# Grouped-query attention: trial maxima over two PSUM banks at a time

**Profiler page.** How to read it: one execution, slowest core, us unless ns; L and a number is a source line. 1 busy time by engine, 2 the same in 40 slices (tenths; PEclk the granted TensorE clock), 3 DMA queues, 4 the chain that set the end, 5 groups by cost and what they waited for, 6 DMA issues and landing times. The chain is left out here.

```text
span 2568.4 us, 37780 instructions
## 1 busy us (share of the span) xinstructions
PE 2060.1 (80%) x13460; PEld 1314.3 (51%) x13460; DVE 1312.2 (51%) x2586; ACT 977.4 (38%) x1579; POOL 637.5 (25%) x497
## 2 busy tenths in 40 slices
PE   5786876788477758599899999989999998946646
PEld 2453554455255543248474664847466484724434
DVE  7445643566044443681836548184654818425332
ACT  3542554354233332342524334253433425312112
POOL 5111221122033330240705124070522407002110
PEclk9888988999688888799999999999999999975556
DMA  4678465875510004100000000000000000000000
GB/s 125 132 141 158 86 124 113 152 124 106 129 33 8 4 13 152 45 14 14 15 26 16 26 16 6 20 16 26 16 26 16 2 24 15 0 25 6 10 27 19
DMA packets 78024, 130.19 MB, mean 51 GB/s; under 512 B 11348, under 2 KB 70369, under 8 KB 77155
## 3 DMA queue, kind: packets, MB, share of 16 engines
q1 hardware_dynamic: 74756, 121.94, 21.5%
q10 hardware_dynamic: 3168, 6.88, 0.7%
HBM read 105.98 MB, written 22.82 MB: 50 GB/s over the span
## 5 line engine op out<-in xcount | busy, mean ns | idle before, releaser
L1127 POOL TENSOR_TENSOR gqa_by_cos<-gqa_normed,gqa_cos 128x416 f32<-128x416 f32 (+1 forms) x144 | 193.2, 1342 | 692.8 <-DVE gqa_normed L1377 692.8
L1387 DVE TENSOR_TENSOR gqa_by_sin<-gqa_normed,gqa_sin 64x416 f32<-64x416 f32 (+2 forms) x288 | 293.5, 1019 | 6.9
L1219 PE MATMUL gqa_big_ps<-gqa_weights_ctxT,gqa_weights_wk 128*128 128x416 f32 (+1 forms) x520 | 217.2, 541 | 42.3 <-DVE gqa_normed L1377 31.5
L1193 ACT ACTIVATE gqa_prob<-gqa_big_ps 128x1024 f32<-128x1024 f32 x112 | 114.6, 1024 | 306.0 <-PE gqa_big_ps L1285 306.0
L1280 PE MATMUL gqa_big_ps<-gqa_q,gqa_k 128*128 128x256 f32 (+1 forms) x896 | 230.9, 380 | 0.0
L1293 PEld LDWEIGHTS gqa_pv_ps<-gqa_v,gqa_prob 128*128 128x128 f32 (+1 forms) x1792 | 216.3, 191 | 18.3 <-issue 3.5
L1293 PE MATMUL gqa_pv_ps<-gqa_v,gqa_prob 128*128 128x129 f32 (+1 forms) x1792 | 219.3, 275 | 0.0
L1248 PE MATMUL gqa_pv_ps<-gqa_weights_wv,gqa_weights_ctxT 128*128 128x512 f32 x448 | 214.4, 610 | 0.0
L1130 POOL TENSOR_TENSOR gqa_k<-gqa_by_cos,gqa_by_sin 128x416 f32<-128x416 f32 (+1 forms) x128 | 159.1, 1243 | 67.3 <-DVE gqa_by_sin L1387 67.3
L1280 PEld LDWEIGHTS gqa_big_ps<-gqa_q,gqa_k 128*128 128x128 f32 (+1 forms) x896 | 155.9, 183 | 33.7
L1219 PEld LDWEIGHTS gqa_big_ps<-gqa_weights_ctxT,gqa_weights_wk 128*128 128x128 f32 x520 | 92.8, 193 | 147.8 <-DVE gqa_normed L1377 73.7
(11 more groups left out here) (383 smaller groups left out, 3598.1 us busy)
## 6 DMA issues: line engine op xcount, KB each, us to landing
cross_k_stack<-cross_k_spread SPq DMA_DIRECT2D x32, 672.0 KB, 14.4
cross_k_stack<-cross_k_spread SPq DMA_DIRECT2D x32, 528.8 KB, 11.0
gqa_weights_ctxT<-in_ctxT SPq DMA_DIRECT2D x7, 1601.0 KB, 6.4
cross_k_spread<-cross_k_parts SPq DMA_DIRECT2D x24, 448.0 KB, 17.3
cross_k_spread<-cross_k_parts SPq DMA_DIRECT2D x24, 352.5 KB, 2.8
gqa_pos<-in_pos SPq DMA_DIRECT2D x10, 800.5 KB, 4.1
gated_weights_wqk<-in_ctxT SPq DMA_DIRECT2D x4, 1601.0 KB, 10.9
cross_ctxT<-in_ctxT SPq DMA_DIRECT2D x4, 1601.0 KB, 21.3
```

The costliest lines, as they stand in the source:

```text
L1127: g.tensor_tensor(view(by_cos[:, n % 2, :]), view(normed[:, n % 2, :]), table(cos), ALU.mult).then_inc(by_cos_done.sem, 1)
L1193: a.activation(prob[0:n, j % 2, :, :], big_ps[0:n, both:both + 2, :].rearrange("p c (i k) -> p (c i) k", i=4), ACT.Exp).then_inc(prob_done ...
L1219: mm = pe.matmul(big_ps[:, n % 3, 0:hi - lo], wk[:, m, g * D:(g + 1) * D], ctxT[:, m, lo:hi], start=(m == 0), stop=(m == CH - 1))
L1387: last = v.tensor_tensor(view(by_sin[:, n % 2, :])[dst], view(now)[src], table(sin[src, :]), ALU.mult)
```

**Old kernel.**

| | us |
|---|---|
| median of 3 runs | 2557.23 |
| the profiled execution | 2570.09 |
| its span | 2568.4 |
| PE busy | 2060.1 (80%) |
| DVE busy | 1312.2 (51%) |
| ACT busy | 977.4 (38%) |
| L1396 trial maxima, DVE, 256 instructions | 131.2 busy, 22.3 idle before them |
| L1248 value products, PE, 448 instructions | 214.4 busy |

**Reference program.**

```python
def _L1_xattn_ref(draft_hidden, context_hidden, Wq, Wk, Wv, Wo, ...):
    q = (draft_hidden @ Wq.T).reshape(bsz, draft_len, H, HD)
    q = _rms_norm(q, q_norm_w).transpose(0, 2, 1, 3)
    kv_in = jnp.concatenate([context_hidden, draft_hidden], axis=1)
    k = (kv_in @ Wk.T).reshape(bsz, total_len, KVH, HD)
    v = (kv_in @ Wv.T).reshape(bsz, total_len, KVH, HD).transpose(0, 2, 1, 3)
    k = _rms_norm(k, k_norm_w).transpose(0, 2, 1, 3)
    q = _rope(q, draft_position_ids)
    k = _rope(k, full_position_ids)
    k = jnp.repeat(k, N_REP, axis=1)
    v = jnp.repeat(v, N_REP, axis=1)
    scores = jnp.einsum('bhqd,bhkd->bhqk', q, k) * SCALE
    probs = jax.nn.softmax(scores, axis=-1)
    attn = jnp.einsum('bhqk,bhkd->bhqd', probs, v)
...
x = x + _L1_xattn_ref(_layernorm(x, axis=-1), ctx_2048, ...)
```

**Change tried.** The four cuts of 417 or 416 columns become four windows of 417 columns each, starting at 0, 416, 832 and 1248, so that they overlap by a column at three places. Two banks are reduced by one instruction over 2 x 417 columns. The first product of each half of a pair waits until the half's two banks have been reduced. The places of the value blocks stay.

```diff
--- before.py
+++ after.py
@@ -952,6 +952,8 @@
     ALL = CTX + SEQ
     CUTS = [0, 417, 833, 1249, ALL]
     COLS = list(zip(CUTS[:-1], CUTS[1:]))
+    TRIAL = -(-ALL // 4)
+    TRIALS = [ALL // 4 * c for c in range(4)]
     WIDE = 512
     KEYS = [(k, min(P, ALL - k)) for k in range(0, ALL, P)]
     K_UNITS = KV * len(COLS)
@@ -992,7 +994,7 @@
         q_sb = S.sb("q", [P, H, SEQ])
         q_low = S.sb("q_low", [P, H, SEQ], BF16)
         v_sb = S.sb("v", [P, len(KEYS), KV, D + 1])
-        peaks = S.sb("peaks", [P, len(COLS), PAIRS])
+        peaks = S.sb("peaks", [P, 2, PAIRS])
         neg_peak = S.sb("neg_peak", [P, P])
         peak_block = S.sb("peak_block", [P, PAIRS, P], BF16)
         prob = S.sb("prob", [P, 2, PAIRS, P])
@@ -1032,8 +1034,8 @@
         low_done = S.sig("low_done", per=UNITS)
         v_done = S.sig("v_done", per=len(KEYS))
         v_copied = S.sig("v_copied", per=len(KEYS))
-        trial_done = S.sig("trial_done", per=PAIRS * len(COLS))
-        peak_done = S.sig("peak_done", per=PAIRS * len(COLS))
+        trial_done = S.sig("trial_done", per=PAIRS * len(TRIALS))
+        peak_done = S.sig("peak_done", per=PAIRS * 2)
         neg_peak_done = S.sig("neg_peak_done")
         peak_turned = S.sig("peak_turned")
         peak_block_done = S.sig("peak_block_done", per=2)
@@ -1259,12 +1261,12 @@
                         values(j)
                     pe.wait_ge(low_done.sem, low_done.at(b, UNITS))
                     for i in range(PAIRS):
-                        for c, (lo, hi) in enumerate(COLS):
-                            m = i * len(COLS) + c
-                            if m >= 4:
-                                pe.wait_ge(peak_done.sem, peak_done.at(b, m - 3))
-                            pe.matmul(big_ps[:, m % 4, 0:hi - lo], q_low[:, 2 * i:2 * i + 2, :],
-                                                    k_low[:, i // 2, lo:hi], start=True, stop=True).then_inc(trial_done.sem, 1)
+                        for c, lo in enumerate(TRIALS):
+                            m = i * len(TRIALS) + c
+                            if i >= 1 and c % 2 == 0:
+                                pe.wait_ge(peak_done.sem, peak_done.at(b, 2 * (i - 1) + c // 2 + 1))
+                            pe.matmul(big_ps[:, c, 0:TRIAL], q_low[:, 2 * i:2 * i + 2, :],
+                                      k_low[:, i // 2, lo:lo + TRIAL], start=True, stop=True).then_inc(trial_done.sem, 1)
                             if m in VALUES_BY_TRIAL:
                                 values(VALUES_BY_TRIAL[m])
                     pe.wait_ge(neg_peak_done.sem, neg_peak_done.at(b))
@@ -1390,12 +1392,12 @@
                         if n >= 1:
                             low_copy(b, n - 1)
                     low_copy(b, UNITS - 1)
-                    for m in range(PAIRS * len(COLS)):
-                        i, c = m // len(COLS), m % len(COLS)
-                        v.wait_ge(trial_done.sem, trial_done.at(b, m + 1))
-                        v.tensor_reduce(peaks[:, c, i:i + 1], big_ps[:, m % 4, 0:COLS[c][1] - COLS[c][0]],
-                                                     AX.X, ALU.max).then_inc(peak_done.sem, 1)
-                    v.wait_ge(peak_done.sem, peak_done.at(b, PAIRS * len(COLS)))
+                    for i in range(PAIRS):
+                        for half in range(2):
+                            v.wait_ge(trial_done.sem, trial_done.at(b, i * len(TRIALS) + 2 * half + 2))
+                            v.tensor_reduce(peaks[:, half, i:i + 1], big_ps[:, 2 * half:2 * half + 2, 0:TRIAL],
+                                            AX.XY, ALU.max).then_inc(peak_done.sem, 1)
+                    v.wait_ge(peak_done.sem, peak_done.at(b, PAIRS * 2))
                     v.tensor_reduce(neg_peak[:, 0:PAIRS], peaks[:, :, :].rearrange("p c i -> p i c"),
                                                      AX.X, ALU.max, negate=True).then_inc(neg_peak_done.sem, 1)
                     v.wait_ge(peak_turned.sem, peak_turned.at(b))
```

**Predicted.** VectorE sets the pace until TensorE must insert value products, then TensorE does. Later block starts of 0.5 + 0.95 + 0.95 + 0.8 = 3.2 us a batch, 26 us over 8, gave 2584 us, range 2573 to 2602 us.

**Outcome.** Change in run time: +1.3%.

The changed kernel takes 2592.49 us (median of 4 runs, 2582.47 to 2604.55) where the one before takes 2558.91 in the same runs: a ratio of 1.0128, 95% interval 1.0089 to 1.0167. It is slower, and inside the predicted range.

A forecast was written before the change was run, and what follows sets the result against it.

The forecast's parts named there:

- The distance: Trial stage, trial 15 to value block 10: 0.71 us before, 1.65 us after, since trial 18 waits for the whole reduce.
- The parts of that sum: Trial 18's wait: 0.37 us product to reduce, 0.99 us reduce, about 0.3 us release, weights and one product; 1.65 us.
- blocks 10 and 11: Value blocks in the trial stage: block 10 starts 0.95 us later, block 11 another 0.95 us.
- block 12: Value block after trial 30: by the same wait, starts about 0.8 us later.
- block 9: Value block after trial 14, at half clock before it: starts 0.2 to 0.8 us later, 0.5 in the sum.
- VectorE's saving: Trial stage reduces: two banks go from 1.00 to about 0.90 us, 12 us off VectorE in the whole kernel at most.
- refilling a pair: Before block 9, at half clock: refilling a pair of banks takes about as long as the other pair's reduce.
- The rival: TensorE, held by value blocks, refills pairs in time and VectorE's 12 us saving counts: 2545 us; chance of faster 0.05.
- The half clock: Lower TensorE activity could bring the half clock into one value block, adding to the range's upper end.

**Why the prediction was right.**

**The forecast was 26 us or 1% slower, and the kernel is 1.28% slower (0.89 to 1.67%).** The attention layer alone grew by 26.8 us, from 1227.7 to 1254.5. The median moved by 33.6 us, 8 us past the forecast; the interval, 23 to 43 us, holds the layer's figure, executions of one kernel spread over 20 us, and what the other 7 us are no trace shows.

**The main cause: four value blocks stand between the two products of a pair of banks, and the wide reduce makes TensorE wait for that pair.** A value block is four value products that TensorE makes between the trial products. With one reduce per bank, TensorE started four trial products and then the next value block 0.71 us after the first of them. With one reduce per two banks, the fourth of these products needs both banks of a pair whose second bank was only filled after the block before: it waits for the whole reduce. The distance became 1.65 us, as forecast. The parts of that sum were a little off and cancel: 0.38 us from product to reduce (forecast 0.37), 1.03 of reduce (0.99), 0.24 for release, weights and a product (0.3). The other steps came as forecast too: blocks 10 and 11 0.94 us later each (forecast 0.95), block 12 0.81 (0.8), and block 9, counted from the first trial product, 0.57 (0.2 to 0.8, with 0.5 in the sum). Eight times these 3.26 us is 26.1 us, where the layer lost 26.8. Moving the blocks to stand between pairs, with the wide reduces kept, brought the kernel from 2592.49 back to 2560.95 us and the layer to 1227.8. This settles it: the place of the blocks against the pairs makes the loss, and not the wide instruction.

**A late start of the reduce alone already costs.** With 32 single reduces, but each pair's first one held until both banks were written, the kernel took 2577.62 us (1.0076 times the one before), and the stage, from the first reduce to the first turned maxima, was 1.59 us longer, for 1.7 forecast. With both banks released together it took 2579.40 us, for 2574 forecast. In both, the distance from block 10 to block 11 was 2.93 us in every batch, between the 2.43 of before and the 3.37 of the change: half of the wait each. The rest of their losses is in part clock: in some batches block 9 ran at half clock almost to its end (up to 3.62 us), and so did a stretch behind the stage.

**What TensorE's order means.** The Trainium skill's page "PSUM — Partial Sum Buffer" (section "Engine vs sequencer instructions") says that matrix products start and complete in program order. The traces agree: value block 10, which needs none of the awaited banks, starts only after trial 18 has got its bank (1136.16, then 1136.34).

**VectorE's saving was smaller than said, and worth nothing.** The prediction put it at 12 us at most, from 0.99 us for a wide reduce. It had taken 0.97 ns a column from two unlike reduces, one of a bank and one that makes eight maxima out of 32 columns kept on chip in SBUF; the wide reduce against the single one gives 1.06 ns ((1.025 - 0.581) / 417). A wide reduce takes 1.02 us, and at full clock the pace of two banks is 0.935 us ((3.83 - 1.025) / 3) against 2 x 0.499, which is 0.063 us saved per pair, 8 us in all at most. Before block 9, at half clock, the pace is 1.00 us ((7.02 - 1.025) / 6), no faster than two single reduces: refilling a pair takes as long as reducing the other, as forecast. From block 9 on, TensorE sets the pace. The rival, that this saving would count (2545 us), was tried with the blocks between pairs: wide and single reduces took 2560.95 and 2559.48 us, and ten runs of each leave some 5 us either way. The wide ones kept VectorE busy 5.8 us less (125.4 against 131.2) and idle 9.6 us more.

**Joining and splitting where VectorE does not set the pace.** The Trainium skill's page "Perfetto Trace Analysis" (section "Optimizing Scalar/DVE Operations") gives about 125 ns of overhead for each VectorE instruction on PSUM, and says that grouping can help if the engine is saturated, while breaking instructions up may let work finish sooner where VectorE is not saturated but leaves gaps on other engines. The traces agree with the second half: TensorE's products waited 33.9 us for the wide reduces and 1.2 us for the single ones. For the overhead the measurement decides: joining two reduces saved 63 ns of pace, half the page's figure.

**What the prediction left loose.** The half clock that might have reached a further value block in the changed kernel did not: blocks 10 to 13 ran at full clock in all eight batches. It reached a stretch behind the stage instead, in every second batch (a granted clock of 0.57 over 4 us where it was 1.00), which cost 1.9 us in all and is in no term of the forecast.

**What to carry to other kernels.**

Joining two small instructions of a consumer also joins their waits: the buffers fill and come free two at a time. Before doing it, look in the producer's program for work that stands inside such a group; it delays the consumer's start by all of its length, and the producer then waits for the whole consumer behind it. If the group must be kept, move that work to the group's border. That took away the whole loss here (2592.49 to 2560.95 us). Expect a gain at most where the consumer sets the pace and the producer refills a group faster than the consumer empties one; no run here shows such a gain.

**What the runs showed that was not expected.**

- Small waits of TensorE can go with a loss of clock that adds to them. With banks released by pairs and single reduces the layer lost 24.0 us, of which the waits are 16. Value block 9 ran at 0.50 of the clock to its end in the second batch (3.62 us) and rose within the block in the first (2.56 us). The stage ranged from 21.87 to 23.30 us over eight batches of one execution, where it is within 0.03 us in the kernel before and within 0.21 in the changed one.
- The clock can fall far from the place that was changed. Some 57 us after the trial stage, in instructions that no kernel changed, the granted clock of TensorE was 1.00 throughout in the kernel before, and fell to the half level for some microseconds in half of the batches of the changed kernel, and in all batches of the kernel with 32 single reduces and the blocks between pairs. It cost some 0.46 us each time; what decides it is not shown.
- Executions of the kernel before spread over 20 us (2546.66 to 2567.05), and the untouched layers over 14 us between six traces, so the layer's own span in the trace was the sharper measure.
